# Encoder with two-expert routing: eight shared PSUM banks, a ring of probability tiles, and products moved to column tiles

### Which function is being tuned?

```python
def reference(x, txt, ...):
    # x (32, 1, 224, 224), txt (32, 32, 64): 784 patch tokens + 32 text tokens = 816 tokens of 64 features
    xp = patches of 8 x 8 pixels of x                       # (32, 784, 64)
    h = concatenate([einsum('bnk,dk->bnd', xp, W) + b, txt], axis=1)
    n = layernorm(h)
    Q, K, V = n @ Wq + bq, n @ Wk + bk, n @ Wv + bv
    h = h + softmax(Q @ K.T / 8) @ V
    n = layernorm(h)
    rh = relu(n @ router_w1 + router_b1)                    # 32 features
    top_w, top_i = top_k(softmax(rh @ router_w2 + router_b2), 2)   # 2 of 6 experts
    share = softmax(top_w)
    h1 = relu(einsum('bsd,edh->bseh', n, expert_w1) + expert_b1)
    h2 = relu(einsum('bseh,ehf->bsef', h1, expert_w2) + expert_b2)
    out = einsum('bsef,efo->bseo', h2, expert_w3) + expert_b3
    return h + sum(share * out of the two chosen experts)
```

### What does the change do?

- `ps_attn` and `ps_moe` are no longer kept apart: all eight banks are one pool, and the two sums become uses of it (`blend`, `moe`). The plan of banks and the order of each engine's steps are rewritten.
- The probabilities are a ring of ten tiles instead of seven; the keys have three buffers instead of two, `result` two instead of four.
- `hidden2` writes two column tiles of 64 partitions instead of one product of 128. The expert bias, one fp32r product of 408 columns before, becomes eight f32 products of 102 columns on column tiles.
- The three passes that computed the query again for the shift are dropped: ScalarE keeps the query in f32 (`query_exact`), TensorE spreads only the maxima, VectorE adds the two, ScalarE rounds to the high part and GpSimd makes the low part.
- The routing weights are turned by one transpose of 48 columns instead of four of 128, and three small VectorE steps that split them into high and low parts go.

The core of the diff (bank plans, steps of other engines and preparation cut):

```diff
-SLOT = 64
+SHARES = G * E_
...
-WORK = 6
+WORK = 8
+PREP_BANKS = (WORK - 2, WORK - 1)
+PROBS = 10
+SUMS = ("blend", "moe")
...
+    def prob(self, stage, t):
+
+        return (NT * (self.at - LAG[stage]) + t) % PROBS
...
-                filled += 1
+                filled += name[0] not in SUMS
...
-        ps_attn = ctx.enter_context(nc.psum_tensor("ps_attn", [P, 512], F32))
-        ps_moe = ctx.enter_context(nc.psum_tensor("ps_moe", [P, 512], F32))
+        prep_small, prep_wide = [work[k] for k in PREP_BANKS]
...
-        ones_r = sb("ones_r", [P, P], F32R)
+        by_half = sb("by_half", [P, 2, P], F32R)
...
-        b3 = sb("b3", [P, P], F32R)
+        group_rows = sb("group_rows", [P, TT])
+        b3 = sb("b3", [P, TT, P])
...
-        keys = sb("keys", [P, 2, NT, D])
+        keys = sb("keys", [P, RING1, NT, D])
...
+        query_exact = sb("query_exact", [P, 2, HALF])
+        shifted_exact = sb("shifted_exact", [P, HALF])
...
-        probs = sb("probs", [P, NT, TOK])
+        probs = sb("probs", [P, PROBS, TOK])
...
-        wts_hi = sb("wts_hi", [ROWS, G, E_], F32R)
-        wts_pair = sb("wts_pair", [ROWS, G, SLOT])
-        weights_t = sb("weights_t", [P, 2, HALF], F32R)
+        wts = sb("wts", [ROWS, 2, E_, TT])
...
-        exact_t = sb("exact_t", [P, 2, HALF])
+        exact_t = sb("exact_t", [P, 2, ROWS])
...
-        EXPO_AT, GAP_AT, ROUTE = 14, 17, 25
+        EXPO_AT, GAP_AT, ROUTE = 14, 17, 22
...
-                    sp.wait_ge(exact_ready, S.count("T", 1))
-                    for h in range(2):
-                        if S.has("T", 1):
+                    wait_read(sp, use(S, "weights"))
+                    if S.has("T", 1):
+                        for h in range(2):
                             sp.wait_ge(spread_loaded[h], 32 * S.count("T", 1, back=1))
-                        sp.dma_start(share_rows[k, h], exact_t[h * SLOT + 4 * E_:h * SLOT + 5 * E_, k, :]
-                                     ).then_inc(exact_stored, 16)
-                    sp.wait_ge(exact_stored, 32 * S.count("T", 1))
+                    sp.dma_start(share_rows[k].rearrange("h e (t r) -> (h e t) r", t=TT), exact_t[0:SHARES, k, :]
+                                 ).then_inc(exact_stored, 16)
+                    sp.wait_ge(exact_stored, 16 * S.count("T", 1))
...
+            def shifted_low(S):
+                if S.runs("A"):
+                    k = S.side("A")
+                    pool.wait_ge(shifted_hi, S.count("A", 1))
+                    pool.tensor_tensor(shifted[1][:, k, :], shifted_exact[:, :], shifted[0][:, k, :].bitcast(F32),
+                                       ALU.subtract).then_inc(low_shifted, 1)
...
-                                  after=[last_use(S, "shifted", 0), last_use(S, "shifted", 1)]
-                                  if t == 0 else []) for h in range(2)]
+                                  after=[last_use(S, "shift")] if t == 0 else []) for h in range(2)]
+                    if t == 0:
+                        pe.wait_ge(low_shifted, S.count("B", 1))
...
+                    when = use if stage == "B" else last_use
+                    if t == 0:
+                        for i in range(2):
+                            wait_read(pe, last_use(S, "keys", i))
+                        take(S, "blend")
+                    bank = work[when(S, "blend").bank]
                     for h in range(2):
-                        wait_read(pe, (use if stage == "B" else last_use)(S, "scores_t", t, h))
-                        if t == 0:
-                            for i in range(2):
-                                wait_read(pe, last_use(S, "keys", i))
-                        if t == 0 and S.has(stage, 1):
-                            pe.wait_ge(blend_copied, S.count(stage, 1, back=1))
-                        mm = pe.matmul(ps_attn[h * D:(h + 1) * D, 0:HALF], keys[:, S.side(stage), t, :],
-                                       probs[:, t, h * HALF:(h + 1) * HALF],
+                        wait_read(pe, when(S, "scores_t", t, h))
+                        mm = pe.matmul(bank[h * D:(h + 1) * D, 0:HALF], keys[:, S.ring1(stage), t, :],
+                                       probs[:, S.prob(stage, t), h * HALF:(h + 1) * HALF],
                                        start=(t == 0), stop=(t == NT - 1))
...
-                    pe.matmul(bank[:, 0:HALF], w2[:, chunk(c)[1], :], act1[:, c % 4, :], start=True, stop=True
-                              ).then_inc(filled, 1)
+                    for rows in HALVES:
+                        mm = pe.matmul(bank[rows, 0:HALF], w2[:, chunk(c)[1], rows], act1[:, c % 4, :],
+                                       start=True, stop=True)
+                    mm.then_inc(filled, 1)
 
             def expert_bias(S):
                 if S.runs("F"):
                     wait_read(pe, last_use(S, "weights"))
-                    if S.has("F", 1):
-                        pe.wait_ge(moe_copied, S.count("F", 1, back=1))
-                    pe.matmul(ps_moe[:, 0:HALF], b3[:, :], weights_t[:, S.side("F"), :], start=True, stop=False)
+                    bank = take(S, "moe")
+                    for t in range(TT):
+                        for rows in HALVES:
+                            pe.matmul(bank[rows, t * ROWS:(t + 1) * ROWS], b3[:, t, rows], exact_t[:, S.side("F"), :],
+                                      start=(t == 0), stop=False)
 
             def expert_out(S, stage, c):
                 if S.runs(stage):
                     h, q = chunk(c)
-                    wait_read(pe, (use if stage == "F" else last_use)(S, "hidden2", c))
-                    pe.matmul(ps_moe[h * D:(h + 1) * D, 0:HALF], w3[:, q, :], scaled[:, c, :],
+                    when = use if stage == "F" else last_use
+                    wait_read(pe, when(S, "hidden2", c))
+                    pe.matmul(work[when(S, "moe").bank][h * D:(h + 1) * D, 0:HALF], w3[:, q, :], scaled[:, c, :],
                               start=False, stop=(c >= CHUNKS - 2)).then_inc(chunks_done, 1)
...
                     bank = take(S, "weights")
-                    for t in range(TT):
-                        mm = pe.transpose(bank[:, t * ROWS:(t + 1) * ROWS],
-                                          wts_pair[:, 2 * t:2 * t + 2, :].rearrange("p g e -> p (g e)"),
-                                          ident[0:ROWS, 0:ROWS])
-                    mm.then_inc(filled, 1)
+                    pe.transpose(bank[0:SHARES, 0:ROWS], wts[:, :, :, :].rearrange("p h e t -> p (h e t)"),
+                                 ident[0:ROWS, 0:ROWS]).then_inc(filled, 1)
...
-            def shifted_query(S):
+            def max_over_features(S):
+
                 if S.runs("A"):
-                    banks = [take(S, "shifted", h) for h in range(2)]
-                    on_row_tiles(banks, score_w, 0,
-                                 lambda b, h: x1[b][HALVES[h], S.ring1("A"), h * HALF:(h + 1) * HALF], stop=False)
+                    bank = take(S, "shift")
                     pe.wait_ge(diag_ready, S.count("A", len(MAX_TILES)))
                     for h in range(2):
-                        mm = pe.matmul(banks[h][:, 0:HALF], ones_r[:, :], max_diag[:, h * HALF:(h + 1) * HALF],
-                                       start=False, stop=True)
-                    mm.then_inc(filled, 2)
+                        mm = pe.matmul(bank[:, 0:HALF], by_half[:, h, :], max_diag[:, h * HALF:(h + 1) * HALF],
+                                       start=(h == 0), stop=(h == 1))
+                    mm.then_inc(filled, 1)
...
-                    if S.has("B", 1):
-                        act.wait_ge(attended, S.count("B", NT, t + 1, back=1))
-                    act.activation(probs[0:n, t, h * HALF:(h + 1) * HALF], take_from(u)[0:n, 0:HALF],
+                    gone = S.count("B", NT, t + 1) - PROBS
+                    if gone > 0:
+                        act.wait_ge(attended, gone)
+                    act.activation(probs[0:n, S.prob("B", t), h * HALF:(h + 1) * HALF], take_from(u)[0:n, 0:HALF],
                                    ACT.Exp, scale=SCALE).then_inc(drained[u.bank], 1)
...
                     u = use(S, "query", h)
+                    rows = slice(h * D, (h + 1) * D)
                     act.activation(query_hi[:, S.side("E"), h * HALF:(h + 1) * HALF],
-                                   take_from(u)[:, 0:HALF], ACT.Copy).then_inc(drained[u.bank], 1)
-
-            def shifted_high(S, h):
+                                   take_from(u)[:, 0:HALF], ACT.Copy)
+                    act.activation(query_exact[rows, S.side("E"), :], work[u.bank][rows, 0:HALF], ACT.Copy
+                                   ).then_inc(drained[u.bank], 1)
+
+            def shifted_high(S):
                 if S.runs("A"):
-                    u = use(S, "shifted", h)
-                    rows = slice(h * D, (h + 1) * D)
-                    act.activation(shifted[0][rows, S.side("A"), :], take_from(u)[rows, 0:HALF], ACT.Copy
```

(241 more changed lines are left out.)

2451 lines of the change are left out of this document (1111 added, 1340 removed).

### Where does the old version spend its time?

How to read it: one execution, slowest core, us unless ns; L and a number is a source line. 1 busy time by engine, 2 the same in 40 slices (tenths; PEclk the granted TensorE clock), 3 DMA queues, 4 the chain that set the end, 5 groups by cost and what they waited for, 6 DMA issues and landing times.

```text
span 1013.3 us, 21376 instructions
## 1 busy us (share of the span) xinstructions
PE 958.0 (95%) x6490; PEld 604.1 (60%) x6490; DVE 796.5 (79%) x2216; ACT 524.7 (52%) x1217; POOL 384.1 (38%) x452
## 2 busy tenths in 40 slices
PE   2389999999999999999999999999999999999997
PEld 1356666666666656666666656666666666665543
DVE  0477888888888888888888878888888788887674
ACT  0046655555555556555555655555555655554542
POOL 2145544334443433444343344434334443441310
PEclk9999999999999999999999999999999999999999
DMA  2111023333321333332133333223333322222224
GB/s 29 17 18 14 12 53 59 68 68 66 66 48 36 59 68 68 66 67 55 28 59 68 69 66 65 50 34 58 69 68 68 64 51 34 50 60 62 66 71 115
DMA packets 158603, 56.01 MB, mean 55 GB/s; under 512 B 119964, under 2 KB 158493, under 8 KB 158493
## 3 DMA queue, kind: packets, MB, share of 16 engines
q1 hardware_dynamic: 155784, 54.37, 27.0%
q10 hardware_dynamic: 2708, 0.28, 0.2%
HBM read 47.27 MB, written 7.31 MB: 54 GB/s over the span
## 4 chain that ended last, share of the span: by engine, by line
PE 70%; DMA 12%; SPq 6%; DVE 6%; issue 3%; ACT 1%; POOL 0%; ACTq 0%; DVEq 0%; POOLq 0%
PE ps_attn L1151 14%; PE work L1126 13%; PE work L1166 11%; DMA spread<-share_rows 9%; PE work L1114 7%; PE ps_moe L1180 5%; PE work L1137 5%; SPq L871 3%; PE work L1262 3%; DMA share_rows<-exact_t 3%; PE work L1280 3%; DVE scaled L2462 2%; PE work L1305 2%; PE work L1219 2%; PE work L1251 1%
## 5 line engine op out<-in xcount | busy, mean ns | idle before, releaser
L1787 ACT ACTIVATE probs<-work 128x408 f32<-128x408 f32 (+1 forms) x448 | 210.1, 507 | 238.1 <-PE work L1126 237.9
L2439 DVE TENSOR_REDUCE row_max<-work 128x1 f32<-128x408 f32 (+1 forms) x448 | 243.5, 575 | 58.8 <-PE work L1137 55.1
L1151 PE MATMUL ps_attn<-probs,keys 128*64 128x408 f32 x896 | 190.5, 520 | 0.0
L968 POOL TENSOR_TENSOR max_diag<-ident,minus_max 128x512 fp32r<-128x512 f32 (+2 forms) x96 | 61.0, 637 | 292.5 <-DVE minus_max L2450 292.2
L1166 PE MATMUL work<-act,w 128*128 128x408 f32 x384 | 165.0, 529 | 0.7 <-ACT act L1800 0.7
L2462 DVE SCALAR_TENSOR_TENSOR scaled<-work,minus_b,spread 128x408 f32<-128x408 f32 x192 | 121.2, 636 | 21.6 <-PE work L1166 5.7
L938 POOL TENSOR_TENSOR rstd<-var,minus_half 102x8 f32<-102x8 f32 x64 | 104.8, 1637 | 72.1 <-DVE var L2327 72.1
L1800 ACT ACTIVATE act<-work 128x408 f32<-128x408 f32 x192 | 95.6, 514 | 59.0 <-PE work L1114 55.2
L1137 PE MATMUL work<-x_hi,query_hi 64*128 64x408 f32 x448 | 92.4, 413 | 10.7 <-DVE lg L2343 7.5
L926 POOL TENSOR_TENSOR mean<-total,one_of_d 102x8 f32<-102x8 f32 x64 | 13.0, 204 | 215.7 <-DVE total L2318 215.7
L1151 PEld LDWEIGHTS ps_attn<-probs,keys 128*64 128x64 f32 x896 | 55.8, 135 | 62.9 <-issue 50.3
(11 more groups left out here) (161 smaller groups left out, 1701.0 us busy)
## 6 DMA issues: line engine op xcount, KB each, us to landing
spread<-share_rows SPq DMA_DIRECT2D x128, 306.0 KB, 5.4
pixels<-in_x SPq DMA_DIRECT2D x882, 7.0 KB
out<-result SPq DMA_DIRECT2D x32, 196.0 KB
share_rows<-exact_t SPq DMA_DIRECT2D x64, 9.6 KB
h<-in_txt SPq DMA_DIRECT2D x32, 8.0 KB
out<-result SPq DMA_DIRECT2D x32, 8.0 KB
pixels<-in_x ACTq DMA_DIRECT2D x14, 7.0 KB
w<-in_L_ffn_expert_w SPq DMA_DIRECT2D x4, 48.0 KB
```

The source lines that it names most:

```text
L1151: mm = pe.matmul(ps_attn[h * D:(h + 1) * D, 0:HALF], keys[:, S.side(stage), t, :], probs[:, t, h * HALF:(h + 1) * HALF], start=(t == 0), s ...
L1787: act.activation(probs[0:n, t, h * HALF:(h + 1) * HALF], take_from(u)[0:n, 0:HALF], ACT.Exp, scale=SCALE).then_inc(drained[u.bank], 1)
L2439: dve.tensor_reduce(row_max[0:n, t, h:h + 1], work[u.bank][0:n, 0:HALF], AX.X, ALU.max).then_inc(drained[u.bank], 1)
```

### What were the times without the change?

| | before |
|---|---|
| median of three runs | 1016.45 us (1012.76 to 1019.58) |
| profiled execution, its own time | 1015.06 us |
| span of the profile | 1013.3 us |
| TensorE (PE) busy | 958.0 us, 95% |
| TensorE weight load (PEld) | 604.1 us, 60% |
| VectorE (DVE) | 796.5 us, 79% |
| ScalarE (ACT) | 524.7 us, 52% |
| GpSimd (POOL) | 384.1 us, 38% |
| granted TensorE clock | 0.999 |
| window 500 to 600 us: TensorE busy | 99.2 us |
| window 500 to 600 us: VectorE busy | 82.4 us |

### Faster or slower?

Run time went down by 5.9%.

The kernel now takes 956.0 us (median of four runs, 955.17 to 956.16) against 1015.98 us before on the same chip: a ratio of 0.941, 95% interval 0.938 to 0.944, or 60 us less. The forecast was 967 us, with 940 to 996 us as its range.

The account below looks back on a forecast made before the run. TensorE was taken to bound the kernel. Dropped query passes -19, weight transposes -13, bias +18 and tiling changes -35 us summed to -49 us, about 967 us, range 940 to 996 us.

Parts of the forecast that it names:

- TensorE bounds the kernel, and the other engines keep up: Window 500 to 600 us: TensorE busy 99.2 us, VectorE 82.4; work added to ScalarE and GpSimd leaves them below the bound.
- The three dropped passes of the query, -19 us: TensorE's repeated query: three passes and the switch behind them take 0.67 us, 0.6 counted, over 32 images about -19 us.
- One transpose of the weights instead of four, -13 us: TensorE's routing-weight transposes: dropping three of four saves three quarters of 16.8 us, -13 us.
- The bias as eight f32 products, +18 us: Expert bias on TensorE: 512 records at 0.13 us, column tiles paired side by side, about 33 us against 15.0, +18 us.
- the rival in which they do not: Bias products do not overlap (+52 us), tiling changes cost next to nothing: about 1046 us; slower by over 1% given 0.05.
- Seven changes of tiling at 0.16 us, -35 us: TensorE's steady order: tiling changes fall from 19 to 12; seven at 0.16 us over 32 images, about -35 us.
- the second layer costs as much on column tiles: Second-layer product on TensorE: column tiles should cost as much as the full array, 0.68 us before another full-array product.
- Little idle time is left to recover: TensorE's waits: wider ring and eight banks should keep it fed, with little idle left to recover; no term in the sum.
- The gain holds for all 32 images: Whole kernel: time should move by what a step of TensorE's order gains or loses, times 32 images.

### Why was the forecast near, and what its sum had wrong?

**The main cause.** The kernel took 956.0 us, 60 us less than before, where 967 us had been forecast. TensorE bounds it in both versions, and a steady step of it is 2.30 us shorter (29.47 to 27.16 us, the mean of 24 steps). The largest part, about half, is changes of tiling: the new order makes 12 instead of 19 between row tiles, column tiles and the full array. With the second layer alone put back on the full array in the new order there were 17, and the step grew by 0.94 us to 28.10 us, the kernel from 956.0 to 982.9 us, with TensorE never idle: 0.19 us a change. Small products that force ten more changes a step cost 0.15 us a change over the same products without a change. Seven changes are so 1.05 to 1.3 us of the 2.30. In the trace a change costs on both sides: about 0.1 us until the first operation of the new tiling starts and 0.05 to 0.1 us more until its second. The Trainium skill states the rule in "TensorEngine Tiling (Array Packing)", section Tiling Modes: changing the tiling mode, and not just the tile, drains TensorE. The delays in these traces agree, and 0.15 to 0.19 us is the price of a change here. (In the old order, the second layer moved alone to column tiles made six more changes for about 0.6 us, 0.1 us each.)

**A wait that went.** The second part, 0.55 us a step, is a wait. In the kernel before, the plan gave one bank to the router's logits and then to the fifth score product of an image, so TensorE had to wait there until VectorE (L2343) had emptied it. These are the fourth and fifth score products (L1137) and the column tiles behind them before the change, and below them the fifth score product (L1161) with its neighbours after it (start, duration, operation, idle time before it and what ended that):

```profile
514.21 0.35 PE L1137 MATMUL work<-x_hi,query_hi 64*128 64x408 f32 x2
514.78 0.45 PE L1137 MATMUL work<-x_hi,query_hi 64*128 64x408 f32 x2 [0.21 <-DVE lg L2343]
515.16 0.99 PE L1151 MATMUL ps_attn<-probs,keys 128*64 128x408 f32 x4
```

```profile
511.80 0.35 PE L1137 MATMUL work<-x_lo,first_w_hi 64*128 64x408 f32 x2
511.99 0.35 PE L1161 MATMUL work<-x_hi,query_hi 64*128 64x408 f32 x2
512.27 2.28 PE L1192 MATMUL work<-act,w 128*64 128x408 f32 x12
```

Undisturbed, a pass inside a run of row tiles takes 0.19 us to the next start and the last one before column tiles 0.28 us, 0.47 us for two. Before the change two took 514.21 to 515.16 = 0.95 us here and 1.02 us on average of the 24 steps (0.53 to 2.52 us), 0.55 us too much. The profile marks only 0.29 us a step as idle, because a matmul's record lasts beyond the next possible start. After the change no idle time is marked in the steady steps. Whether the new plan of banks or the new order ended this wait is not shown: the old order on eight banks was not tried.

**Order and banks.** The new order ran without waits on eight shared banks. With the new order kept and a plan that leaves six banks to all products but the two long sums, the kernel took 1025.9 us, TensorE waited for undrained banks in nearly every step, and the step was 30.01 us. So in these runs the gain of the order depends on the plan of banks; a better plan for six banks was not tried. The ring of ten tiles had no part: with seven the kernel took 956.6 us.

**Step by step:**

- *TensorE bounds the kernel, and the other engines keep up.* Held: in a window of 100 us it is busy 100.0 us, VectorE 83.7; the one wait for VectorE told above had gone.
- *The three dropped passes of the query, -19 us.* Right in a step, too large in total: three passes at the 0.187 us from start to start are 0.56 us, or 14 us over the 25 steady steps. (This term and the next two are priced from the distances in the two traces; none of them was put back alone.)
- *One transpose of the weights instead of four, -13 us.* Mis-sized: 0.36 us a step became 0.18 us, 4.5 us over 25 steps. The term had been read from a busy time (16.8 us), in which records outlast the next start: the four transposes held up the next start for 32 x 0.36 = 11.5 us in all. The Trainium skill says in "Trainium Kernel Development and Optimization", section Performance Expectations, that matmul busy time is a bad metric for how close a kernel is to roofline, because matmuls are pipelined. The trace agrees on the overlap: 16.8 us busy against 11.5 us. Half of the 0.18 us belongs to the change of tiling behind the single transpose, since a record takes 0.09 us inside a run; about 0.1 us of the old bias's 0.36 us is such a change too, and in the sum of the work the two offset each other.
- *The bias as eight f32 products, +18 us.* Mis-sized on the same ground: its 16 records take 0.70 us a step, 0.044 us each, against 0.36 us before for the single product, so +0.34 us a step or +8 us. The two column tiles of a pair do run side by side, since a record of 102 columns takes 0.09 us on the full array; the rival in which they do not, and the kernel slows to 1046 us, did not come true.
- *Seven changes of tiling at 0.16 us, -35 us.* Right in mechanism and nearly in price (0.15 to 0.19 us). It was counted for 32 images; over 25 steady steps it is 26 to 33 us. That the second layer costs as much on column tiles also held (0.69 against 0.68 us), and moving it alone in the old order made the kernel slower, 1026.2 us: the gain lies in its neighbours.
- *Little idle time is left to recover.* This step failed: the forecast put waits at nothing, and the wait for the bank of the logits cost 0.55 us a step, 14 us over 25 steps. That is more than the 11 us by which the kernel came out faster than forecast. The work terms give -0.40 us a step, the changes -1.05 to -1.3 and the wait -0.55, together -2.0 to -2.25 of the 2.30 us.
- *The gain holds for all 32 images.* Also failed, the other way: outside the 24 steps that were measured the span shrank by 4.7 us only, from 306.1 to 301.4 us. In the first 60 us that has a plain reason: TensorE is busy for 21.7 us of them after and 23.1 us before, so less work for it shortens little there. Why the rest of filling and draining gained so little stays open. (From the start to the 8th image's patch transposes it is 13.1 us less, from the 32nd image's to the end 8.4 us more; but these transposes stand earlier in the new step, which moves time from the first part to the last.)

So the sum came near in part by luck. Over 25 steps the traces give -10 us of work, -26 to -33 us of changes and -14 us of the wait, against -14, -35 and nothing in the forecast: work and changes were counted for too many steps, the bias and the transposes were mis-sized against each other, and the wait was left out.

### What carries over to other kernels?

Where TensorE bounds a kernel with mixed tilings, count the changes of tiling in its order and price them from the distances between starts, not from busy times. Here the second layer cost the same on column tiles as on the full array, and its neighbours alone decided whether the move gained (27 us in the new order) or lost (12 us in the old one). Look for waits in the same distances: the busy records hid about half of the one that this kernel had. Before an order with longer runs of one tiling is tried, look at which banks it needs free: here the kernel with the new order was 60 us faster than the one before when eight banks were shared, and 11 us slower than it with one plan for six.

### What had not been expected of the hardware

In the run with the small full-array products six of 24 steady steps took 30.5 us instead of 29.1, although TensorE shows as busy without a break. Two neighbouring windows of that kernel (window, length, busy us of PE, PEld, DVE, ACT, POOL, granted clock, DMA share, GB/s):

```profile
510.00:540.00 30.00, 30.00 (x233) 19.31 (x231) 23.31 (x64) 15.86 (x38) 13.57 (x16) 1.00 0.28 60
540.00:570.00 30.00, 30.00 (x225) 19.73 (x223) 23.30 (x64) 15.95 (x38) 12.30 (x14) 0.94 0.26 56
```

The granted clock is 0.94 over the second window, so a part of it ran at the lower level of 1.2 GHz, and before the fall the engine had done nothing but the usual step with its 22 changes of tiling. As profiled, the kernel after, with 12 changes, shows 1.00 over its steady steps, but so do the kernel before with 19 and the one with the second layer on column tiles in the old order with 25, and the kernel with six banks, with 12 changes and waits, shows 0.94 from 235 to 265 us and from 535 to 565 us. So the number of changes alone does not explain the falls, and what does stays open. A full row of busy time is no proof that the clock stays up.
